# Four attention and expert blocks on one core: ranks by a scan, a deeper tile pipeline, loads one stage ahead, and one fused last stage

### What does this kernel compute?

```python
x = x + L0_xattn(layernorm(x), ctx, mask)
x = x + L0_ffn(layernorm(x))    # top 2 of 8 experts, gelu, F=512
x = x + L1_xattn(layernorm(x), ctx)
x = x + L1_ffn(layernorm(x))    # top 2 of 8, gelu, F=1024, capacity 256 for each choice
x = x + L2_xattn(layernorm(x), ctx)
x = x + L2_ffn(layernorm(x))    # top 2 of 16, silu gate, hidden 128, and a shared expert of 512
x = x + L3_xattn(layernorm(x), ctx)
# L3_ffn: three routings over 12 matrices, top 3 each
xa = xf @ P_w.T
C1, C2, C3 = (route_combine(xa, U, 3) for U in (U1, U2, U3))      # softmax of the top 3, else 0
h = gelu(sum(C1[:, e:e+1] * (xf @ W1[e].T) for e in range(12)))
x = x + sum(C2[:, e:e+1] * (h @ W2[e].T) for e in range(12)) + C3 @ b2
```

### Which lines change?

Ranks: the one-hots are laid out expert by expert, one scan along the tiles (its factor `going` is 0 at the first tile of an expert and 1 elsewhere) gives inclusive counts, and two matmuls over everything replace two for each tile. `behind` is the triangle minus one, so that the inclusive count comes out exclusive. Tile experts: three buffers in place of two, the hidden transposes go out 4 steps after the row's own and the last product 6 steps after, and ScalarE takes the copy of `hT` from VectorE. Loads: the transposed context is loaded once during the L0 projection and kept; the context rows are loaded during the L1 experts; the first two L1 experts' weights are loaded during the L1 router. `combine` in L2 uses the gather buffer. Last block: `addresses` does scores and all three routings together, `mixtures` does both mixtures, gelu, the transposes, the choice and the store in one block, with four weight buffers.

```diff
-            nc.gpsimd.tensor_copy(tri[:, :], trif[:, :])
+            nc.gpsimd.tensor_scalar(behind[:, :], trif[:, :], -1.0, None, ALU.add)
...
-def route_tiles(nc, name, logits, wk, at, beyond, expert_of, iota, tri, ones, over_all):
+def route_tiles(nc, name, logits, wk, at, beyond, expert_of, iota, counting, over_all):
...
-            own.after(nc.vector.tensor_copy(hotb[:, :, :], hot[:, :, :]))
-            own.after(nc.vector.memset(seen[:, 0, :], 0.0))
-            for i in range(1, K * NT):
-                own.after(nc.vector.tensor_tensor(seen[:, i, :], seen[:, i - 1, :], hotb[:, i - 1, :], ALU.add))
-            nc.vector.memset(start[:, :], 0.0).then_inc(s_hot, 1)
+            own.after(nc.vector.tensor_copy(hotb[:, :, :], hot[:, :, :].rearrange("p i e -> p e i")))
+            nc.vector.tensor_tensor_scan(seen[:, :, :].rearrange("p e i -> p (e i)"),
+                                         going[:, 0:E, :].rearrange("p e i -> p (e i)"),
+                                         hotb[:, :, :].rearrange("p e i -> p (e i)"), 0.0, ALU.mult, ALU.add
+                                         ).then_inc(s_hot, 1)
+            nc.vector.memset(start[:, :], 0.0)
...
-            nc.tensor.matmul(total[:, :], ones[:, :], seen[:, n, :], start=True, stop=False)
-            nc.tensor.matmul(total[:, :], ones[:, :], hotb[:, n, :], start=False, stop=True).then_inc(s_total, 1)
-            for i in range(K * NT):
-                nc.tensor.matmul(rank[:, i, :], tri[:, :], hotb[:, i, :], start=True, stop=False)
-                last = nc.tensor.matmul(rank[:, i, :], ones[:, :], seen[:, i, :], start=False, stop=True)
-            last.then_inc(s_rank, 1)
+            nc.tensor.matmul(total[:, :], ones[:, :], seen[:, :, n], start=True, stop=True).then_inc(s_total, 1)
+            nc.tensor.matmul(rank[:, :, :], behind[:, :], hotb[:, :, :], start=True, stop=False)
+            nc.tensor.matmul(rank[:, :, :], ones[:, :], seen[:, :, :], start=False, stop=True).then_inc(s_rank, 1)
...
+    RING = 3
+    UP, HIDDEN, DOWN, LAST = 2, 4, 6, 7
...
-            for s in range(N + 3):
+            for s in range(N + DOWN):
                 if s < N:
                     turn(s)
-                if s == 1:
+                if s == UP:
                     pe.wait_ge(*loaded)
-                if 1 <= s < N + 1:
-                    go_up(s - 1)
-                if 2 <= s < N + 2:
-                    turn_hidden(s - 2)
-                if s >= 3:
-                    go_down(s - 3)
+                if UP <= s < N + UP:
+                    go_up(s - UP)
+                if HIDDEN <= s < N + HIDDEN:
+                    turn_hidden(s - HIDDEN)
+                if s >= DOWN:
+                    go_down(s - DOWN)
...
+                if s >= HIDDEN:
+                    j = s - HIDDEN
+                    act.wait_ge(s_th, j + 1)
+                    if j >= RING:
+                        act.wait_ge(s_dn, j - RING + 1)
+                    nc.scalar.activation(hT[:, j % RING, :, :], th[j % 2][:, :, :], ACT.Identity).then_inc(s_ht, 1)
...
-                if 2 <= s < N + 2:
-                    j = s - 2
-                    dve.wait_ge(s_th, j + 1)
-                    if j >= 2:
-                        dve.wait_ge(s_dn, j - 1)
-                    nc.vector.tensor_copy(hT[:, j % 2, :, :], th[j % 2][:, :].rearrange("p (f n) -> p f n", f=FT)
-                                          ).then_inc(s_ht, 1)
-                if s >= 3:
-                    j = s - 3
+                if s >= LAST:
+                    j = s - LAST
...
-def slot_experts(nc, name, xd, written, ys, at, w1, w2, func, ident):
+def slot_experts(nc, name, xd, written, ys, at, buffers, w1, w2, func, ident, later=()):
...
-            for e in range(E):
-                if e >= 2:
-                    sp.wait_ge(s_up, FT * (e - 1))
+            for e in range(2, E):
+                sp.wait_ge(s_up, FT * (e - 1))
                 sp.dma_start(wa[:, e % 2, :, :], cols(w1[e])).then_inc(s_w[e % 2], 16)
-                if e >= 2:
-                    sp.wait_ge(s_dn, QT * (e - 1))
+                sp.wait_ge(s_dn, QT * (e - 1))
                 sp.dma_start(wd[:, e % 2, :, :], cols(w2[e])).then_inc(s_wd[e % 2], 16)
+            for dst, src, done in later:
+                sp.dma_start(dst, src).then_inc(done, 16)
         @block.gpsimd
...
+def addresses(nc, name, xT, pw, u, wts, iota, ahead):
...
+            pe.wait_ge(s_w, 32)
+            project(0)
+            for b in range(B):
+                if b + 1 < B:
+                    project(b + 1)
+                pe.wait_ge(s_ae, b + 1)
+                for t in range(b * QT, (b + 1) * QT):
+                    if t >= 4:
+                        pe.wait_ge(s_ze, t - 3)
+                    nc.tensor.matmul(pz[t % 4][:, :], aT[:, t * P:(t + 1) * P], us[:, :], start=True, stop=True
+                                     ).then_inc(s_z, 1)
...
+            own = InOrder(dve, s_own)
+            for t in range(NT + 2):
+                if t < NT:
+                    dve.wait_ge(s_z, t + 1)
+                    nc.vector.tensor_copy(z[:, t, :], pz[t % 4][:, :]).then_inc(s_ze, 1)
+                if 1 <= t < NT + 1:
+                    dve.wait_ge(s_ze, t)
+                    for c in range(C):
+                        last = nc.vector.max(top[:, c, t - 1, :], z[:, t - 1, c * E:(c + 1) * E])
+                    last.then_inc(s_top, 1)
+                if t >= 2:
+                    dve.wait_ge(s_top, t - 1)
+                    for c in range(C):
+                        last = nc.vector.max_index(idx[:, c, t - 2, :], top[:, c, t - 2, :], z[:, t - 2, c * E:(c + 1) * E])
...
+def mixtures(nc, name, xT, w, s_w, w1, w2, wts, b2, h, x, ident, out, stored):
...
+    E = w1.shape[0]
+    RW = w.shape[1]
+    RP = 4
+    M = E * NT
+    END = 2 * M + NT
...
+            sp.dma_start(b2s[:, :], b2).then_inc(s_b2, 16)
+            for k in range(RW, 2 * E):
+                sp.wait_ge(s_p, made(k - RW + 1))
+                sp.dma_start(w[:, k % RW, :, :], cols(w1[k] if k < E else w2[k - E])).then_inc(s_w[k % RW], 16)
+            for g in range(NT // 2):
+                sp.wait_ge(s_x, END - NT + 2 * (g + 1))
+                sp.dma_start(rows(out[g * 2 * P:(g + 1) * 2 * P, :]), x[:, 2 * g:2 * g + 2, :]).then_inc(stored, 16)
...
+            def turn(t):
+                pe.wait_ge(s_g, t + 1)
+                if t >= 2:
+                    pe.wait_ge(s_ht, t - 1)
+                for c in range(DC):
+                    last = nc.tensor.transpose(tp[t % 2][:, c * P:(c + 1) * P], h[:, t, c * P:(c + 1) * P], ident[:, :])
+                last.then_inc(s_tr, 1)
+
+            def choose(t):
+                n = M + t
+                pe.wait_ge(s_x, n - RP + 1)
+                nc.tensor.matmul(pp[n % RP][:, :], wT[:, t * P:(t + 1) * P], b2s[:, :], start=True, stop=True
+                                 ).then_inc(s_p, 1)
...
+            for k in range(E):
+                for t in range(NT):
+                    mix(k, t, xT, k * NT + t)
+                    if k == E - 1 and t >= 3:
+                        turn(t - 3)
...
+            for t in range(NT):
+                choose(t)
+                if t < 3:
+                    turn(NT - 3 + t)
+            for k in range(E, 2 * E):
+                for t in range(NT):
+                    if k == E:
+                        pe.wait_ge(s_ht, t + 1)
+                    mix(k, t, hT, M + NT + (k - E) * NT + t)
...
+            for t in range(NT + 3):
+                if t >= 3:
+                    act.wait_ge(s_tr, t - 2)
+                    nc.scalar.activation(hT[:, :, (t - 3) * P:(t - 2) * P],
+                                         tp[(t - 3) % 2][:, :].rearrange("p (c n) -> p c n", c=DC), ACT.Identity
+                                         ).then_inc(s_ht, 1)
+                if t < NT:
+                    act.wait_ge(s_x, M - NT + t + 1)
...
+            for n in range(END):
+                t, k = n % NT, n // NT
+                dve.wait_ge(s_p, n + 1)
+                if n >= NT:
+                    dve.wait_ge(s_x, n - NT + 1)
+                if k == 0:
+                    ins = nc.vector.tensor_scalar(h[:, t, :], pp[n % RP][:, :], wts[:, 0, t, 0:1], None, ALU.mult)
+                elif k < E:
+                    ins = nc.vector.scalar_tensor_tensor(h[:, t, :], pp[n % RP][:, :], wts[:, 0, t, k:k + 1], h[:, t, :],
+                                                         ALU.mult, ALU.add)
+                elif k == E:
+                    ins = nc.vector.tensor_tensor(x[:, t, :], x[:, t, :], pp[n % RP][:, :], ALU.add)
+                else:
+                    e = k - E - 1
+                    ins = nc.vector.scalar_tensor_tensor(x[:, t, :], pp[n % RP][:, :], wts[:, 1, t, e:e + 1], x[:, t, :],
+                                                         ALU.mult, ALU.add)
...
```

(130 more changed lines are left out.)

185 lines of the change are left out of this document (70 added, 115 removed).

### Where does the old version spend its time?

The page is one execution under the profiler, slowest core; times in us unless marked ns, Lnnn a source line. Parts: engine busy times, 40 slices in busy tenths (PEclk is TensorE's granted clock), DMA queues, the critical chain, the costliest instruction groups (busy, mean ns, idle before and its releaser), DMA issues. The chain is left out here.

```text
span 3145.2 us, 36478 instructions
## 1 busy us (share of the span) xinstructions
PE 2490.9 (79%) x11642; PEld 1578.5 (50%) x11668; DVE 1582.8 (50%) x4671; ACT 896.7 (29%) x2030; POOL 526.7 (17%) x652
## 2 busy tenths in 40 slices
PE   6899952499339999998489928676975799589898
PEld 3334441466225656565446624464653233378786
DVE  5377746634455555545400043335447686555454
ACT  3266621111135454545111102011113577100100
POOL 3022200053002222222012100005233111000000
PEclk9899976689659999999689968777998899789998
DMA  6522100421220000000133230003416521000001
GB/s 223 174 77 68 41 11 0 137 68 56 102 92 1 1 1 1 1 1 1 46 109 113 73 117 0 16 28 83 124 59 210 110 81 41 7 21 20 15 21 34
DMA packets 158017, 187.31 MB, mean 60 GB/s; under 512 B 19060, under 2 KB 133888, under 8 KB 156924
## 3 DMA queue, kind: packets, MB, share of 16 engines
q1 hardware_dynamic: 136888, 138.47, 14.2%
q0 software_dynamic: 14176, 40.08, 4.0%
q10 hardware_dynamic: 6768, 6.45, 0.6%
HBM read 139.79 MB, written 45.14 MB: 59 GB/s over the span
## 5 line engine op out<-in xcount | busy, mean ns | idle before, releaser
L1993 POOL TENSOR_SCALAR L1a_prob<-L1a_prob,L1a_rec 128x128 f32<-128x128 f32 (+3 forms) x128 | 143.4, 1120 | 536.5 <-DVE L1a_rec L1917 527.5
L543 DVE CUSTOM_DVE_ANT_0 L0at_junk<-L0at_sq,L_neg_q 128x512 bf16<-128x512 f32 x256 | 167.7, 688 | 79.8 <-PE L0at_sq L440 79.7
L2333 PE MATMUL L3fm_pp<-L3fm_w,L3f_xnT 128*128 128x256 f32 x768 | 168.4, 383 | 28.3 <-DMA L3fm_w<-in_L_W 28.3
L1897 DVE CUSTOM_DVE_ANT_0 L1a_prob<-L1a_sq,L1x_am 128x128 f32<-128x128 f32 (+3 forms) x256 | 112.7, 487 | 153.5 <-PE L1a_sq L1778 153.5
L539 DVE TENSOR_REDUCE L3at_rowmax<-L3at_sq 128x1 f32<-128x512 f32 x256 | 161.3, 684 | 53.3 <-PE L3at_sq L440 52.5
L2333 PEld LDWEIGHTS L3fm_pp<-L3fm_w,L3f_xnT 128*128 128x128 f32 x768 | 147.7, 192 | 48.8 <-DMA L3fm_w<-in_L_W 28.5
L2333 PE MATMUL L3fn_pp<-L3fn_w,L3f_xnT 128*128 128x256 f32 x768 | 167.7, 382 | 4.0 <-DMA L3fn_w<-in_L_W 4.0
L2007 ACT ACTIVATE L1a_prob<-L1a_prob,L1a_neg 128x128 f32<-128x128 f32 (+3 forms) x256 | 140.2, 550 | 89.0 <-DVE L1a_en L1907 89.0
L2333 PEld LDWEIGHTS L3fn_pp<-L3fn_w,L3f_xnT 128*128 128x128 f32 x768 | 147.2, 192 | 24.4 <-DMA L3fn_w<-in_L_W 4.2
L590 ACT ACTIVATE L0at_prob<-L0at_sk 128x512 f32<-128x512 f32 x256 | 139.2, 599 | 65.3 <-PE L0at_sk L467 55.4
L590 ACT ACTIVATE L3at_prob<-L3at_sk 128x512 f32<-128x512 f32 x256 | 134.6, 603 | 45.1 <-PE L3at_sk L464 44.5
(11 more groups left out here) (556 smaller groups left out, 4965.5 us busy)
## 6 DMA issues: line engine op xcount, KB each, us to landing
L1fe_wa<-in_L_w SPq DMA_DIRECT2D x8, 1024.0 KB, 9.0
L1fe_wd<-in_L_w SPq DMA_DIRECT2D x8, 1024.0 KB, 5.9
L0at_qs<-q_parts SPq DMA_DIRECT2D x96, 64.0 KB, 2.3
L0at_ks<-k_parts SPq DMA_DIRECT2D x96, 64.0 KB, 2.3
L3at_qs<-q_parts SPq DMA_DIRECT2D x96, 64.0 KB, 2.3
L3at_ks<-k_parts SPq DMA_DIRECT2D x96, 64.0 KB, 2.3
v_padded<-L0pj_vt POOLq DMA_DIRECT2D x16, 256.0 KB, 3.4
L0mk_mk<-in_maskT SPq DMA_DIRECT2D x4, 1024.0 KB, 9.2
```

Of the source, the lines that this page charges most:

```text
L543: ins = nc.vector.tensor_tensor_reduce(junk[:, k % 2, :], sq[k % NS][:, :], masks["neg_q"][:, (n // NG) * QT + t, :], 1.0, 3.0 * BIG, ALU. ...
L1897: nc.vector.tensor_tensor_reduce(prob[:, n % 2, h, tri_at(t)], sq[h][:, AT[t]:AT[t] + (t + 1) * P], am[:, n // NP, tri_at(t)], 1.0, 3.0 * BIG,
L1993: ins = nc.gpsimd.tensor_scalar(u, u, rec[:, 1, t:t + 1], None, ALU.mult)
L2333: last = nc.tensor.matmul(pp[m % 4][:, :], xT[:, c, t * P:(t + 1) * P], w[:, e % 2, c, :], start=(c == 0), stop=(c == DC - 1))
```

### How fast was the old version?

| | before |
|---|---|
| median of three runs | 3151.05 us (3146.89 to 3154.26) |
| the profiled execution's own time | 3147.19 us |
| its span in the profile | 3145.2 us |
| TensorE matmul busy | 2490.9 us (79%) |
| VectorE busy | 1582.8 us (50%) |
| ScalarE busy | 896.7 us (29%) |
| GpSimd busy | 526.7 us (17%) |
| mean granted TensorE clock | 0.881 of full speed |

### Did it help?

New time over old: 0.9767, so faster.

The changed kernel takes 3074.5 us (median of four runs, 3073.29 to 3081.19). The kernel before, run beside it on the same chip, takes 3148.97 us. The ratio is 0.9767, with a 95% interval of 0.9746 to 0.9789: 74.5 us less.

A forecast was written before the change was run, and what follows sets the result against it. No single engine was taken to bound the kernel: each stage has its own limit, and the change works mostly in idle stretches. 15 + 25 + 4 + 15 + 25 = 84 us; 3151 - 84 = 3067 us, range 3040 to 3088 us.

The forecast's parts named there:

- Ranks by a scan: Routers' rank counts: one scan replaces 31 dependent adds; 5.5 us for each of two tiled routes, 4 for the third: 15 us.
- Loads a stage ahead: Context loads save 14.25 and about 8 us, less 4 given back; earlier expert weights save 7 us: together 25 us.
- The price: 4 us given back because the first context load's 2 MB queue in front of small loads in the stage before.
- Last block: Last stage: batched route begun during the projection ends 15 us earlier; between and after the mixtures 25 us are saved.
- the third choice: Last block: the choices were counted at 8 us among what is left of 42.5 us between and after the mixtures.
- Gated tile experts: TensorE with its own issue sets the pace at 2.29 us a tile; 4 us gained for 48 tiles, nothing in the ungated stage.
- slowed by its semaphores: Fused mixtures, strongest way to slower: each of 384 products 0.3 us later loses 115 us, giving 3182 us; slower overall: chance 0.03.
- a gated tile at 1.7 us: Gated tile experts, strongest way to much faster: a tile at 1.7 us gives 3043 us for the whole; no separate chance.

### Why was the prediction right, and where two steps missed?

The forecast was 3067 us in a range of 3040 to 3088 us; the kernel takes 3074.5 us. The main cause of the gain is TensorE's idle time that the change removed, most of it at the joints between stages, while TensorE's busy time stayed (2490.9 us before, 2483.3 us after). Two parts of it were shown by undoing them. With the mixtures, gelu, transposes, choice and store put back as stages of their own the kernel took 3099.7 us, 25.2 us more. With the two context loads put back ahead of their layernorms it took 3101.3 us, 26.8 us more, of which some 3 us are no effect of the loads. The rest, the ranks, the earlier expert weights and the batched routing, is read from the traces alone.

Point by point:

- **Ranks by a scan, forecast 15 us: right.** The chains of adds of 6.05, 2.98 and 6.19 us became scans of 0.69, 0.69 and 1.23 us. From the start of the count to the first use of the ranks the three routers took 10.1, 5.2 and 13.0 us and now take 4.5, 1.4 and 7.8 us, 14.6 us less.
- **Loads a stage ahead, forecast 25 us net: right in sum.** The idle times of 8.64 and 14.25 us ahead of two layernorms became 0.3 us each. The wait for L1's first gathered rows fell from 15.41 to 9.72 us. The price was put at 4 us: ScalarE now waits 4.0 us for the small layernorm loads behind the context in the queue, and the transposes there start their last piece 4.3 us later. That makes 24 us. But the step that laid this price on the context load holds only in part: with the loads put back, 1.8 to 2.6 us of it returned.
- **Last block, forecast 40 us: right in sum.** From the transposes of its layernorm to the end of the span it fell from 434.4 to 396.1 us, 38.3 us: 16.8 us up to the first mixture (forecast 15, with the 3 us for the transposes of the weights counted behind it) and 21.5 us behind it (forecast 25). Within it the third choice, 16 products that contract over 12 rows only, was put too low: all 16 were to take 8 us and took 14.4 us. The trace of before had 13.2 us for them (3123.4 to 3136.6), at a mean granted clock of 0.61; 8 us is nearer the rate of the full clock. With the operands padded from 12 to 128 rows they took 7.6 us.
- **Gated tile experts, forecast 4 us gained: wrong, 8 us lost.** The forecast read rightly that TensorE with its own issue sets the pace and that the waits between engines don't; then 4 us of gain had no ground. What was missed is that such a stage can get slower when its steps are moved apart. It took 107.8 us before and 116.0 us after, and 108.0 us with the old tile experts put back alone. With the distances between the steps put back, but the new buffers and ScalarE's copy kept, it took 108.9 us. With the expert's number fixed at 0, so that nothing is read into a register, a tile took 1.6 us with either pipeline, and the whole kernel 3042.9 us with the steps far apart and 3040.4 us with the old tile experts. With the steps far apart the first read of the number takes 494 ns instead of 300 ns (medians), the products come 4.7 us slower in all, and filling and draining the pipeline takes 2.4 us more. That the read takes longer is measured; what makes it longer was not found.

The four sums were 15, 25, 40 and 4 us; measured they are about 15, 24, 38 and -8 us. These are 69 of the 72.5 us between the two traces, and the other 3 to 4 us were not assigned. With -8 for 4 the forecast would have been 3079 us. In part the time came out close by luck. The gain missed by 9.5 us (84 forecast, 74.5 measured) and the time by 7.5 us, since the kernel before took 3149.0 us beside the changed one in place of 3151.05 us. Some 4 us were gained that nothing in the forecast stands for. And in the last block the choices, 6.4 us too low, met routes that ended sooner than forecast.

Of the two ways in which it might have come out otherwise, neither came. The fused first mixture wasn't slowed by its semaphores: its products take 168.9 us in 768 pieces, against 168.4 us before. And a gated tile at 1.7 us was out of reach for a deeper pipeline: it took leaving out the read of the expert number.

The Trainium skill says in "TensorE: Matmul & The Clock Gate", Part 1, "What's actually happening", that the gate is set by how busy TensorE has been. By the busy time that the profile shows, this trace differs in the third choice: TensorE was busy for 11.50 of 11.50 us and the granted clock was 0.50 (1.2 GHz), after 2.8 us of the same 12-row products, mixed with transposes, at 1.00 (2.4 GHz). It stayed at 0.50 through the first 5.5 us of the second mixture's 128-row products and was at 0.99 in the 10 us behind, and the same number of choices with 128 rows kept it at 1.00. The busy share must be taken with care: in the 2.8 us of alternation it was full as well, though padding made each pair 0.34 us shorter there. So the measurement shows that the busy share in a profile doesn't tell the clock; whether it is the number of rows that counts or something that goes with it isn't settled by one padded kernel.

### What carries over to other kernels?

Before a pipeline is made deeper, look at what stands ahead of the idle time of the engine that sets the pace. If it is "issue" and not another engine, more buffers and more distance between steps give nothing and can cost; what helps is fewer register reads (here 28 us of 108 in 48 tiles, with what hangs on them). Idle time of all engines at the joints between stages was the gain that came as forecast: a load with nothing beside it, a store that waits for the last piece, short stages that could overlap their neighbours. And a product with few rows of contraction should be checked for its granted clock, as zero rows cost nothing that the trace shows and gave back 9.6 us here (6.8 us in the products themselves, 2.8 us in those behind them).

### What did the runs show of the hardware that was not expected?

- TensorE products of 12 rows, back to back, lowered the granted clock from 1.00 to 0.50 though TensorE counts as busy without a gap; padding to 128 rows kept it at 1.00, and back to back a choice took 0.43 us in place of 0.88. The fall came after 2.8 us of such products in the changed kernel, and later in another one, where the first of them back to back still took 0.43 us each.
- A read of a number from SBUF into a register of TensorE's queue takes 300 ns, with 0.17 us of register operations behind it, and the weight loads that follow wait (0.33 us for issue). In the gated tiles two such reads, with the addresses made from them, turn 1.6 us into 2.2 us. The same instruction at the same place took 494 ns (medians) when the pipeline around it was spread over 6 steps in place of 3; in two more kernels with 6 steps it took 423 and 488 ns.
- One scan over 256 bf16 elements a partition takes 0.69 us, and over 512 1.23 us, where 31 dependent adds of 8 or 16 elements took 6.05 and 6.19 us.
